# The last stage of an attention and mixture-of-experts block: order of statistics, adds, powers and plane sums

## The edit

On VectorE the statistics and variances of all five groups come first, and all of its adds behind them. On GpSimd the five powers and shifts come first, and its adds behind them. The pairs added on GpSimd are now 6, 8, 10 and 12 (four) instead of 0, 2, 3, 6, 7 and 10 (six). On TensorE the near sums of banks 3 to 7 wait until the rows of the late plane's closing expert, 13, have landed; all eight late sums stand ahead of the last sums, where two of them stood between.

```diff
-        ON_POOL = (0, 2, 3, 6, 7, 10)
+        ON_POOL = (6, 8, 10, 12)
...
-            last_shift(0)
-            for n in range(1, len(LAST)):
+            for n in range(len(LAST)):
                 last_shift(n)
-                last_adds(n - 1)
+            for n in range(len(LAST)):
+                last_adds(n)
...
             for b in range(8):
                 sum_running(b)
+            for b in range(3):
+                sum_near(b)
+            pe.wait_ge(scattered[closing(LATE) % OB], 16 * NS * (closing(LATE) // OB + 1))
+            for b in range(3, 8):
+                sum_near(b)
             for b in range(8):
-                sum_near(b)
-            for b in range(6):
                 sum_late(b)
-            for b in range(2):
-                sum_last(b)
-            sum_late(6)
-            for b in range(2, 4):
-                sum_last(b)
-            sum_late(7)
-            for b in range(4, 8):
+            for b in range(8):
                 sum_last(b)
...
             for n in range(len(LAST)):
                 last_stats(n)
                 last_var(n)
-                if n >= 2:
-                    last_add(n - 2)
-            for n in range(len(LAST) - 2, len(LAST)):
+            for n in range(len(LAST)):
                 last_add(n)
```

## The program it belongs to

```python
x = x + _layernorm(attention(_layernorm(x), ...))          # x: 16 x 256 tokens of 128 features
# mixture of experts over T = 4096 tokens, E = 16 experts, C = 512 tokens each
scores = softmax(flat_x @ gate_w.T).T
topk_weight, topk_idx = top_k(scores, C)                    # per expert
xg = flat_x[topk_idx]
h = gelu(xg @ Wg.T) * (xg @ Wu.T)
eo = (h @ Wd.T) * topk_weight[..., None]
flat_out = zeros_like(flat_x).at[topk_idx.reshape(-1)].add(eo.reshape(-1, d))
shared = gelu(x @ Sg.T) * (x @ Su.T) @ Sd.T
x = x + _layernorm(flat_out + shared)
```

## Baseline

| what | value |
|---|---|
| median of 3 runs | 371.61 us (371.12 to 372.24) |
| the profiled execution's own time | 375.28 us |
| its span | 373.5 us |
| granted TensorE clock, mean of the span | 0.931 |
| busy shares of PE, DVE, ACT, POOL | 86%, 68%, 49%, 64% |
| statistics of 32 tiles, DVE L1751 | 7.0 us busy |
| normalisation of 32 tiles, ACT L1295 | 11.7 us busy |
| last store issued, end of the span | 370.2, 373.5 us |

### One profiled run, no edit

How to read it: one execution, slowest core, us unless ns; L and a number is a source line. 1 busy time by engine, 2 the same in 40 slices (tenths; PEclk the granted TensorE clock), 3 DMA queues, 4 the chain that set the end, 5 groups by cost and what they waited for, 6 DMA issues and landing times. The chain is left out here.

```text
span 373.5 us, 6632 instructions
## 1 busy us (share of the span) xinstructions
PE 322.7 (86%) x1884; PEld 226.0 (60%) x1884; DVE 252.2 (68%) x821; ACT 183.3 (49%) x478; POOL 239.6 (64%) x295
## 2 busy tenths in 40 slices
PE   2997999997587999588999999999999999896840
PEld 1885878887434556475777777777776666642310
DVE  4863576675878777836656898999898876400392
ACT  1661686766244897315555555555555544000164
POOL 3426487777514453377777787778778778783194
PEclk9998999999558999959999999999999999999695
DMA  8995123332339999823644999969596882678525
GB/s 235 322 419 217 56 71 110 103 126 72 99 44 289 401 406 403 347 57 112 189 123 137 351 377 339 317 212 319 153 366 133 307 305 40 165 154 245 209 58 166
DMA packets 49295, 79.89 MB, mean 214 GB/s; under 512 B 12912, under 2 KB 31856, under 8 KB 49264
## 3 DMA queue, kind: packets, MB, share of 16 engines
q1 hardware_dynamic: 42560, 69.74, 53.7%
q0 software_dynamic: 6336, 8.92, 10.4%
q10 hardware_dynamic: 368, 0.86, 0.7%
HBM read 43.59 MB, written 31.72 MB: 202 GB/s over the span
## 5 line engine op out<-in xcount | busy, mean ns | idle before, releaser
L674 POOL DMA_INDIRECT ffn_plane<-eo,place x64 | 80.2, 1254 | 20.1 <-issue 20.1
L654 POOL DMA_INDIRECT xg<-token_table,idx x64 | 65.7, 1026 | 28.0 <-issue 26.2
L1009 PEld LDWEIGHTS bank<-w_down,hid 128*128 128x128 f32 x512 | 59.6, 192 | 3.5 <-issue 1.4
L1009 PE MATMUL bank<-w_down,hid 128*128 128x128 f32 x512 | 59.8, 275 | 0.9 <-issue 0.9
L1690 DVE TENSOR_TENSOR hid<-gelu,bank 128x512 f32<-128x512 f32 x64 | 43.7, 685 | 25.1 <-ACT gelu L1247 14.3
L1247 ACT ACTIVATE gelu<-bank 128x512 f32<-128x512 f32 x64 | 38.4, 601 | 25.5 <-PE bank L987 20.7
L985 PE MATMUL bank<-xgT_hi,w_gu_hi 128*128 128x512 f16 x128 | 48.5, 379 | 1.5 <-DVE xgT_lo L1672 1.5
L986 PE MATMUL bank<-xgT_lo,w_gu_hi 128*128 128x512 f16 x128 | 48.5, 379 | 0.0
L987 PE MATMUL bank<-xgT_hi,w_gu_lo 128*128 128x512 f16 x128 | 48.5, 379 | 0.0
L1258 ACT ACTIVATE eo<-bank,weight 128x128 f32<-128x128 f32 x60 | 17.1, 368 | 42.2 <-PE bank L1009 42.2
L1295 ACT ACTIVATE xn<-bank,fin_less,fin_rstd 128x128 f32<-128x128 f32 x32 | 11.7, 465 | 40.0 <-POOL fin_less L699 40.0
(11 more groups left out here) (262 smaller groups left out, 710.9 us busy)
## 6 DMA issues: line engine op xcount, KB each, us to landing
ffn_plane<-hid SPq DMA_DIRECT2D x22, 1024.0 KB, 14.6
xT<-ffn_plane SPq DMA_DIRECT2D x20, 512.0 KB, 6.4
w_gu<-in_w_experts SPq DMA_DIRECT2D x16, 512.0 KB
early<-ffn_plane SPq DMA_DIRECT2D x16, 512.0 KB, 6.8
w_down<-in_w_experts SPq DMA_DIRECT2D x16, 256.0 KB
x_sb<-in_x SPq DMA_DIRECT2D x8, 256.0 KB, 4.9
xT_now<-xT SPq DMA_DIRECT2D x16, 128.0 KB, 2.0
token_table<-xr SPq DMA_DIRECT2D x16, 128.0 KB, 1.9
```

The costliest lines, as they stand in the source:

```text
L654: nc.gpsimd.indirect_dma_start(out=xg[:, k, t, :], out_offset=None, in_=table[:, :], in_offset=bass.IndirectOffsetOnAxis(ap=idx[:, n, t:t ...
L674: nc.gpsimd.indirect_dma_start(out=planes[plane_of(n)][:, :], out_offset=bass.IndirectOffsetOnAxis(ap=place[:, n, t:t + 1], axis=0), in_=e ...
L1009: last = nc.tensor.matmul(made, hid[:, k, c, t * P:(t + 1) * P], w_down[:, k, c * P:(c + 1) * P], start=c == 0, stop=c == IC - 1)
```

## Timing with the edit

Change in run time: -0.65%.

Over 20 executions of each kernel the changed one took 370.85 us (median, 367.38 to 373.80) and the kernel before 373.96 us; its first three executions, which gave 371.61, were on its low side. The ratio of the changed kernel to the one before is 0.9935, 95% interval 0.9908 to 0.9961: 0.65% faster, or 2.4 us of 374. The ratio is taken from undisturbed executions alone, so it is not the ratio of the medians, which lie 3.1 us apart. The forecast was 367.9 us in 366.0 to 370.0: the right side, too large a gain, and from too low a level. Each profile shows one execution: the one after took 372.43 us, on the slow side of the changed kernel's twenty.

What follows compares the result with a forecast made beforehand. Two chains bound the end: TensorE's sums feeding VectorE's statistics, and GpSimd's powers releasing ScalarE. A gain of 4.2 less 0.3 for stores, about 3.9 us (2.3 at half clock), led to 367.9 us, range 366.0 to 370.0.

Steps and rivals of the forecast that it cites:

- The gap ahead of the last sums shrinks from 3.1 to 1.3 us: TensorE before the last plane lands: late passes fill its wait, so it idles 1.3 us in place of 3.1.
- The hold only moves a gap: TensorE's near sums: after three, it waits for expert 13's rows until near 334.2, a new gap of 1.9 us.
- The clock holds: TensorE's granted clock: the 1.9 us gap resembles an earlier 1.67 us one, so last sums end near 354.5, not 358.7.
- GpSimd's powers set the end before, ScalarE behind the change: Tail: GpSimd ends near 362; ScalarE becomes the limit, ending near 365, the last add near 365.5 instead of 369.7.
- Stores later and closer together, 0.3 us: Stores at the end: they start later and closer together, priced at 0.3 us against the 4.2 us gain.
- The way to a slower kernel, a clock that falls in the new gap and stays low: TensorE: clock stays at half, 42 passes of 0.86 us end near 370, time about 377 us; slower given 0.05.

## Afterwards

### Why the prediction was right on the side and too large in the gain

The main cause of the measured 0.65% is that TensorE's sums end earlier. With TensorE's part of the change alone the kernel was 0.53% faster (interval 0.19% to 0.87%); with the order of statistics, powers and adds alone 0.21% (from 0.53% faster to 0.11% slower). The two add up to 0.74%, about the whole. The two intervals overlap, so the ranking rests on their middles; that TensorE's part alone gains is clear of the noise, that the order alone does is not. Within TensorE's part it is the place of the late sums, not the hold (five of the eight near sums wait until expert 13's rows have landed): without the hold the changed kernel was 0.70% faster than the one before, as good as with it. That the late sums alone give the rest follows by difference; no run moved only them.

- **The gap ahead of the last sums shrinks from 3.1 to 1.3 us: right.** It was 1.06 us, and the last sums began at full clock, before at half.
- **The hold only moves a gap: the forecast saw the new gap of 1.9 us but did not say that it then buys nothing.** The late sums began at 338.56 instead of 338.41: before, they waited for their load; with the hold they stand right behind the held near sums, which end no sooner.
- **The clock holds: this step failed.** The forecast looked for a fall only in the new gap among the near sums, and there it was right: behind 1.66 us the clock stayed at 1.00. It passed over the waits at the last sums: 1.06 us for their first load, which it had at 1.3, and 0.68 us for the second, to which it gave no size. Behind these two the clock fell to 0.50 at 349.0 in the profiled execution, and the sums ended at 356.43 instead of 354.5. With TensorE's part alone, gaps of 1.10 and only 0.17 us left the clock at 1.00: the last 14 passes took 6.28 us instead of 7.97, and the sums ended 10.7 us behind the last loads' issue instead of 12.9. Of these 2.2 us the slower passes are 1.7; the rest is the second load, which came later. ScalarE's second group of tiles, which hangs on the sums, started 12.3 us behind that issue in the changed kernel and 10.6 with TensorE's part alone. The same list of sums lost the clock in a second profiled execution, with VectorE's adds put back between its statistics, so it held in one of three; how often it held in the executions that were timed is not known. The forecast priced the full clock at a gain of 3.9 us and the half clock at 2.3, and set its number at 3.7; 2.4 was measured by the ratio, 3.1 between the medians. That the clock is what the gain lacks is read from these traces; the kernels with filled gaps were not faster than the changed one clear of the noise.
- **GpSimd's powers set the end before, ScalarE behind the change: right.** The last power started at 360.95 instead of 366.00, and ScalarE ran 28 activations in 9.89 us without a gap, to 365.76 where 365 was forecast: its start hangs on the second group's statistics, and so on the sums. The statistics of all banks ended at 359.93, forecast 358.6. A power with its shift took 1.6 to 2.4 us here and 1.6 to 2.5 before; the forecast's 2.7 stands in no row.
- **Stores later and closer together, 0.3 us: the size was near, the reason was another.** The last add ended 3.4 us earlier, the span 2.9: behind the last add the end stood 4.23 us instead of 3.77. The stores did close up. All statistics now stand ahead of the first add, so the first store goes out 17.1 us behind the last loads' issue instead of 15.0, and then 2.10 MB leave at some 285 GB/s without a pause. But the last store, issued as the last add ends, landed 2.6 us later in both kernels; the 0.46 us stand behind that, where SyncE waits for TensorE's queue (1.0 us instead of 0.5). In the changed kernel, with the order alone, without the hold and with two of TensorE's gaps filled by multiplications with zeros, the end stood 9.94, 9.99, 9.94 and 9.95 us behind the first store; the last add, too, stood 5.71 us behind it in all four, so they do not tell whether the stores' bytes or the adds set the end. Since the transfers already run without a pause, an earlier last add would win little unless the first store leaves earlier too; this is an argument that no run tested. With TensorE's part alone the stores kept their pauses and that execution ended 26.5 us behind the last loads' issue, before even the changed kernel's 27.0.
- **The level.** The forecast took its difference from 371.61 us, the median of three executions. Twenty of the same kernel gave 373.96. Of the 2.95 us by which the forecast missed, 2.35 are this level, and only 0.6 the gain between the medians (3.1 instead of 3.7). The measured ratio taken from 371.61 would be 369.2, inside the range.
- **The way to a slower kernel, a clock that falls in the new gap and stays low, half occurred.** In one execution with two gaps filled, the gap in the near sums was 2.23 us and the clock was 0.50 from 336 to 338, but it was back at 1.00 from 340 on; a clock that stays low to the end of the sums was seen in no run.

What stays open: how much the changed kernel would gain from a clock that holds in every execution. With zeros multiplied in its gaps it was 0.85% and 1.0% faster than the kernel before, but both intervals reach the changed kernel's 0.65%, and in the profiled executions the first last sum came 1.6 us (fills and an earlier fall of the clock together) and 2.5 us (fills, in an execution in which TensorE was late ahead of them too) later behind the loads than in the changed kernel. Adds put back between the statistics sent three stores out early and left the time where it was (0.74%).

### What to carry to other kernels

Work that waits for nothing new belongs into the gap ahead of the last arrival, and whatever stands behind that arrival should be only what needs it; holding back work so that it fills a gap is worth something only if it doesn't open another of the same size. Before taking adds out of a chain, look at what the adds release: here stores that went out in bursts during the stage became one block behind it, and transfers without a pause should leave little for an earlier last add to win. Before a price is put on such a block, look at what the end waits for: here the last store landed as soon behind the last add as before. Where a clock level decides a term of the sum, look at every gap ahead of that term, not only at the one that the change opens, and weigh both branches rather than take the better one.

### What the runs showed of the hardware

- At the last sums, two idle stretches of TensorE with 1.1 us of work between them were followed by a fall of its granted clock to 0.50 where they were 1.06 and 0.68 us (changed kernel), 1.61 and 0.22 us (without the hold) and 1.68 and 0.84 us (adds put back between the statistics); 1.10 and 0.17 us (TensorE's part alone) were not. Single gaps of 1.66 us in the near sums and of 1.67 us ahead of the late sums left the clock at 1.00; 2.23 and 2.15 us at the same places were followed by 0.50. Where fills left TensorE no gap, from 326.4 to 357.3 us, the clock stayed at 1.00.
- VectorE's add of 128x256 took 0.42 us in the kernel before where GpSimd had nothing to do (at 369.31). In the changed kernel the last three took 1.98 us in all, most of it while GpSimd did adds of its own at 0.78 us, and the longest of its twelve 0.94 us. The Trainium skill, page "SBUF — State Buffer", section "SBUF: two separate sides", has VectorE and GpSimd share one pair of ports, which is held by one of them for a whole instruction; VectorE's operations with two inputs from that memory are among them when GpSimd's reads it too. The trace agrees as far as adds beside adds go. Beside GpSimd's power of 1.21 us (from 360.95) VectorE's eight adds from 359.84 ran on, 2.77 us in all, so a hold for the whole of that instruction does not show.
- Stores of 256 KB in rows of 512 bytes, eight in a row, ran at about 285 GB/s with the share of the DMA engines at 0.9 or more, where the loads of the last plane ran at 384 (windows, 347 to 349 us).
